# Order of matrix work around the row maxima, start-up loads, and the queue of the maximum rows in an attention and expert layer

**Trace summary.** How to read it: one execution, slowest core, us unless ns; L and a number is a source line. 1 busy time by engine, 2 the same in 40 slices (tenths; PEclk the granted TensorE clock), 3 DMA queues, 4 the chain that set the end, 5 groups by cost and what they waited for, 6 DMA issues and landing times.

```text
span 837.0 us, 14471 instructions
## 1 busy us (share of the span) xinstructions
PE 775.1 (93%) x4972; PEld 259.4 (31%) x4972; DVE 697.8 (83%) x1322; ACT 604.3 (72%) x797; POOL 388.1 (46%) x531
## 2 busy tenths in 40 slices
PE   6886999999999999989999999999999999999975
PEld 3221222223233333323233333323233323333324
DVE  3686788999988989999988989998999999999303
ACT  2312778777788778878788778787787878787861
POOL 5324554235565547255566557242524242424352
PEclk9755999999999999999999999999999999999997
DMA  4253201453101211463101011453201010100110
GB/s 109 40 65 52 52 15 34 52 96 53 46 22 49 56 30 39 60 97 49 50 17 53 28 36 39 58 95 47 53 3 47 8 40 16 30 26 27 35 39 13
DMA packets 49624, 37.18 MB, mean 44 GB/s; under 512 B 20632, under 2 KB 42912, under 8 KB 49552
## 3 DMA queue, kind: packets, MB, share of 16 engines
q1 hardware_dynamic: 48634, 35.77, 21.7%
q10 hardware_dynamic: 918, 0.49, 0.3%
HBM read 15.16 MB, written 2.40 MB: 21 GB/s over the span
## 4 chain that ended last, share of the span: by engine, by line
PE 76%; DVE 12%; ACT 4%; issue 3%; DMA 2%; POOL 1%; SPq 1%; DVEq 0%; ACTq 0%; POOLq 0%
PE ps_o L1175 26%; PE ps_m L1055 18%; PE ps_s L1140 14%; DVE mx L940 9%; PE ps_s L1123 8%; ACT prob L811 3%; PE ps_s L1098 2%; DMA q_st<-ms_t 2%; PE ps_s L978 1%; PE ps_s L1106 1%; PE ps_m L1183 1%; ACT rc L779 1%; PE ps_s L970 1%; PE ps_s L1005 1%; PE ps_s L1113 1%
## 5 line engine op out<-in xcount | busy, mean ns | idle before, releaser
L940 DVE TENSOR_REDUCE mx<-ps_m 128x1 f32<-128x512 f32 x1024 | 638.6, 682 | 67.6 <-PE ps_m L1055 67.1
L811 ACT ACTIVATE prob<-ps_s 128x1024 f32<-128x1024 f32 x512 | 504.1, 1022 | 51.0 <-PE ps_s L1140 36.4
L1055 PE MATMUL ps_m<-k_st,q_st 48*128 48x512 bf16 x1024 | 255.2, 393 | 26.9 <-DVE mx L940 25.9
L1175 PE MATMUL ps_o<-prob,v_ring 128*32 128x512 f32 x2048 | 273.0, 605 | 0.1
L1140 PE MATMUL ps_s<-q_st,k_st 51*128 51x512 bf16 x1024 | 222.3, 385 | 13.7 <-DMA q_st<-ms_t 7.6
L1055 PEld LDWEIGHTS ps_m<-k_st,q_st 48*128 48x128 bf16 x1024 | 73.2, 94 | 317.9 <-DVE mx L940 280.3
L650 POOL TENSOR_TENSOR zm<-z_t,oh_bc 128x1024 f32<-128x1024 f32 x30 | 86.3, 2899 | 19.4 <-DMA oh_bc<-max_rows 19.4
L1123 PE MATMUL ps_s<-ew_t,zm 128*128 128x128 f32 x480 | 86.4, 306 | 4.0 <-POOL zm L650 4.0
L658 POOL TENSOR_TENSOR x<-x,e_sb 128x256 f32<-128x256 f32 x45 | 32.7, 727 | 113.9 <-ACT e_sb L797 111.6
L797 ACT ACTIVATE e_sb<-ps_s 128x128 f32<-128x128 f32 x120 | 33.2, 277 | 71.5 <-PE ps_s L1123 70.0
L1123 PEld LDWEIGHTS ps_s<-ew_t,zm 128*128 128x128 f32 x480 | 65.0, 197 | 34.1 <-issue 20.5
(11 more groups left out here) (130 smaller groups left out, 470.8 us busy)
## 6 DMA issues: line engine op xcount, KB each, us to landing
oh_bc<-max_rows SPq DMA_DIRECT2D x15, 512.0 KB, 3.8
q_st<-split_sb SPq DMA_DIRECT2D x96, 64.0 KB
k_st<-split_sb SPq DMA_DIRECT2D x48, 128.0 KB
rc<-rc SPq DMA_DIRECT2D x48, 64.0 KB, 2.0
xres<-in_L_attn_x SPq DMA_DIRECT2D x32, 64.0 KB, 2.3
out<-x SPq DMA_DIRECT2D x31, 64.0 KB, 2.1
a_raw<-o_sb SPq DMA_DIRECT2D x60, 32.0 KB
a_rden<-rden_t SPq DMA_DIRECT2D x15, 128.0 KB
```

Of the source, the lines that this page charges most:

```text
L811: nc.scalar.activation(prob[:, s % SLOTS, :, :].rearrange("p a q -> p (a q)"), src[:, :], ACT.Exp, scale=SCALE).then_inc(s_sfree, 1)
L940: nc.vector.tensor_reduce(mx[:, hq % 2, j, a, tile, half_k:half_k + 1], src[:, :], AX.X, ALU.max).then_inc(s_mfree, 1)
L1055: mm(to[:, :], q_st[rows, par, half, 2 * hg + a, tile * P:(tile + 1) * P], k_st[rows, par, 2 * hg + a, half_k * HALF:(half_k + 1) * HALF], ...
L1175: ins = mm(ps_o[i * CG:(i + 1) * CG, :], v_ring[:, g % 2, tile, i, :], prob[:, (v + i // 2) % SLOTS, i % 2, :], start=tile == 0, stop=tile ...
```

**Timings so far.**

| | before |
|---|---|
| time, median of 3 runs | 839.01 us (838.88 to 839.82) |
| profiled execution: time, span | 838.88 us, 837.0 us |
| busy: TensorE, VectorE, ScalarE, GpSimd | 93%, 83%, 72%, 46% |
| shares of the chain of waits: all TensorE; VectorE's maxima (L940); ScalarE | 76%; 9%; 4% |
| first projection matmul (weights, L985) waits until | 7.15 us, for the load of the q and k biases |
| granted TensorE clock, 25 to 100 us; 100 to 700 us | about 0.66; 1.00 |

**Task.**

```python
q = q * cos + _rotate_half(q) * sin
k = k * cos + _rotate_half(k) * sin
attn = jnp.einsum('abhqd,abhkd->abhqk', q, k) * scale
attn = jax.nn.softmax(attn, axis=-1)
out = jnp.einsum('abhqk,bhkd->abhqd', attn, v)
...
scores = jnp.einsum('bsh,eh->bse', x, gate_w)
chosen = jnp.argmax(scores, axis=-1)
onehot = jax.nn.one_hot(chosen, gate_w.shape[0], dtype=x.dtype)
expert_out = jnp.einsum('bsh,efh->bsef', x, expert_w)
return x + jnp.einsum('bsef,bse->bsf', expert_out, onehot)
```

**Modification.** In even turns from turn 28 on, TensorE does the maximum block j=0 after the scores, right ahead of the lump, where it did it ahead of them. ScalarE, which makes the rows' copy, also issues their two DMAs, in place of SyncE. At the start the bias load has a semaphore and two small matmuls of its own, behind the first tokens; the projections of q's second half go from ahead of the first picks into turns 1 and 3; the last 12 stacking loads of batch 0 start at turn 21, one a turn. The layer norm, transposes, projections and rotations of later batches are moved to other turns, so that mostly one piece falls in one turn.

```diff
+T_LATE_Q, T_LATE_QK = T_ROWS + 2, (1, 3)
...
-    turns = {"load": (-96,), "stats": (-32, -31, -30, -29), "root": (-27,), "xn": (-25, -13), "xt": (-19, -11, 1, 7),
-             "qk": (-3, 13, 25, 55), "turned": (-2, 14, 26, 56), "rope": (2, 19, 39, 61), "split": (8, 28, 51, 71), "v": (45, 53, 57, 61), "stack": (76,)}
+    turns = {"load": (-96,), "stats": (-44, -38, -30, -22), "root": (-15,), "xn": (-13, -10), "xt": (-7, -5, 25, 27),
+             "qk": (-3, 13, 29, 45), "turned": (-2, 14, 30, 46), "rope": (1, 19, 39, 54), "split": (7, 22, 51, 71), "v": (57, 59, 61, 77), "stack": (76,)}
...
-             ("rope", 0): 33, ("split", 0): 36, ("rope", 1): 39, ("split", 1): 42, ("qk", 2): 43, ("turned", 2): 44, ("rope", 2): 49, ("split", 2): 53}
+             ("rope", 0): 33, ("split", 0): 36, ("rope", 1): 39, ("split", 1): 42, ("qk", 2): 43, ("turned", 2): 44, ("rope", 2): 49, ("split", 2): 53, ("qk", 3): 55, ("turned", 3): 56, ("rope", 3): 61}
...
+    yield "biases",
...
-    yield "late qk", 0
...
+        if t in T_LATE_QK:
+            yield "late qk", 0, T_LATE_QK.index(t)
...
+                eng.dma_start(q_st[rows, b % 2, half, :, :], split_sb[heads, 0, Q_PARTS[r], half * HALF:(half + 1) * HALF]).then_inc(s_stack[b % 2] if b or not half else s_stack0, 16)
+
+        def stacked(b):
+
+            return 16 * (LOADS * (b // 2 + 1) - (EACH if b % 2 == 0 else 0))
...
-            sp.dma_start(b_cols[:, :], qkv_b[0:2 * D].rearrange("(c p) -> p c", p=P), allow_slow_non_contiguous=True).then_inc(s_wqkv, 16)
-            sp.wait_ge(s_wqkv, 32)
+            sp.dma_start(b_cols[:, :], qkv_b[0:2 * D].rearrange("(c p) -> p c", p=P), allow_slow_non_contiguous=True).then_inc(s_bqk, 16)
+            sp.wait_ge(s_wqkv, 16)
+            sp.wait_ge(s_bqk, 16)
...
-                hq = due(t, T_ROWS + 1, TURNS, HALVES)
-                if hq is not None:
-                    g, half = divmod(hq, 2)
-                    a = g % PER_BATCH * 2
-                    sp.wait_ge(s_sfree, S_AT["rows", hq] + 1)
-                    for j in range(PAIR):
-                        rows = SPLITS * 2 * UT
-                        sp.dma_start(q_st[j * ROW_TILE + STACK:j * ROW_TILE + SUMS, stack_of(g), half, a:a + 2, :],
-                                     ms_t[j * rows:(j + 1) * rows, hq % 2, :]).then_inc(s_mrow[hq % 2], 16)
...
-                    for at in [t - turn_of("stack", b)] if b else [2 * t, 2 * t + 1]:
+                    if b == 0:
+                        now = [2 * t, 2 * t + 1] if t < EACH else [2 * EACH + t - T_LATE_Q] if t >= T_LATE_Q else []
+                    else:
+                        now = [t - turn_of("stack", b)]
...
-            nc.scalar.activation(w_t[:, :, :].rearrange("p c d -> p (c d)"), src[:, 0:5 * P], ACT.Copy)
-            nc.scalar.activation(b_qk[:, :, :].rearrange("p a b -> p (a b)"), src[:, 5 * P:5 * P + 4], ACT.Copy).then_inc(s_sfree, 1)
+            nc.scalar.activation(w_t[:, :, :].rearrange("p c d -> p (c d)"), src[:, 0:5 * P], ACT.Copy).then_inc(s_sfree, 1)
...
+            src = filled_with("biases",)
+            nc.scalar.activation(b_qk[:, :, :].rearrange("p a b -> p (a b)"), src[:, 0:4], ACT.Copy).then_inc(s_sfree, 1)
...
+                act.wait_ge(s_sfree, S_AT["biases",] + 1)
...
-            late_qk(0)
...
+                if t in T_LATE_QK:
+                    a = T_LATE_QK.index(t)
+                    src = filled_with("late qk", 0, a)
+                    nc.scalar.activation(rc1[:, 0, a, :], src[:, 0:HALF], ACT.Identity, bias=b_qk[:, a, 0:1]).then_inc(s_sfree, 1)
...
+                    g, half = divmod(hq, 2)
+                    a = g % PER_BATCH * 2
+                    act.wait_ge(s_sfree, S_AT["rows", hq] + 1)
+                    for j in range(PAIR):
+                        rows = SPLITS * 2 * UT
+                        act.dma_start(q_st[j * ROW_TILE + STACK:j * ROW_TILE + SUMS, stack_of(g), half, a:a + 2, :],
+                                      ms_t[j * rows:(j + 1) * rows, hq % 2, :]).then_inc(s_mrow[hq % 2], 16)
...
-            mm(to[:, 4 * P:5 * P], w_nat[:, 2, :], ident, start=True, stop=True)
-            for a in range(2):
-                ins = mm(to[:, 5 * P + 2 * a:5 * P + 2 * a + 2], id_perm[:, a, :], b_cols[:, :], start=True, stop=True)
-            ins.then_inc(s_sfull, 1)
+            mm(to[:, 4 * P:5 * P], w_nat[:, 2, :], ident, start=True, stop=True).then_inc(s_sfull, 1)
...
+            to = fill_s("biases",)
+            pe.wait_ge(s_bqk, 16)
+            for a in range(2):
+                ins = mm(to[:, 2 * a:2 * a + 2], id_perm[:, a, :], b_cols[:, :], start=True, stop=True)
+            ins.then_inc(s_sfull, 1)
...
-            late_qk(0)
...
-                    pe.wait_ge(s_stack[par], 16 * LOADS * (b // 2 + 1))
+                    pe.wait_ge(s_stack[par], stacked(b))
+                if g == 1 and half == 1 and u == 0 and j == 1:
+                    pe.wait_ge(s_stack0, 16 * EACH)
...
             for t in range(END):
+
+                around = t >= T_PV and (t - T_PV) % 2 == 0
                 if t < UNITS:
-                    for j in (1, 0):
-                        max_of(t, j)
-
+                    max_of(t, 1)
+                    if not around:
+                        max_of(t, 0)
+
+                if t in T_LATE_QK:
+                    a = T_LATE_QK.index(t)
+                    project(fill_s("late qk", 0, a)[:, 0:HALF], 0, a, 1).then_inc(s_sfull, 1)
...
@@ -1141,6 +1167,8 @@
                                  q_st[rows, stack_of(g), half, 2 * hg + a, :], start=True, stop=True)
                         if j == 1:
                             ins.then_inc(s_sfull, 1)
+                if around and t < UNITS:
+                    max_of(t, 0)
```

More of the change, by code:

```diff
@@ L287, in layer_kernel @@
         ps_o = pb("ps_o", [P, HALF])
-        s_x, s_wqkv, s_tables, s_vb, s_rows, s_wtail = sem("x_loaded"), sem("qkv_w_loaded"), sem("tables_loaded"), sem("v_bias_loaded"), sem("tail_rows_loaded"), sem("tail_w_loaded")
+        s_x, s_wqkv, s_bqk, s_tables, s_vb, s_rows, s_wtail = sem("x_loaded"), sem("qkv_w_loaded"), sem("qk_bias_loaded"), sem("tables_loaded"), sem("v_bias_loaded"), sem("tail_rows_loaded"), sem("tail_w_loaded")
         s_ident, s_idbf, s_ones, s_onesl, s_vones = sem("ident_loaded"), sem("ident_bf_made"), sem("ones_made"), sem("ones_placed"), sem("v_ring_ones")
@@ L297, in layer_kernel @@
         s_prod, s_rope, s_hi, s_res, s_mid, s_lo = sem("rotary_products"), sem("rope_made"), sem("high_part"), sem("first_residue"), sem("middle_part"), sem("low_part")
-        s_stack = [sem("stack_loaded_even"), sem("stack_loaded_odd")]
+        s_stack, s_stack0 = [sem("stack_loaded_even"), sem("stack_loaded_odd")], sem("first_stack_late_q_loaded")
         s_turned = [sem("q_turned"), sem("k_turned")]
@@ L343, in load_stack @@
             else:
-                eng.dma_start(q_st[rows, b % 2, half, :, :], split_sb[heads, 0, Q_PARTS[r], half * HALF:(half + 1) * HALF]).then_inc(s_stack[b % 2], 16)
+                eng.dma_start(q_st[rows, b % 2, half, :, :], split_sb[heads, 0, Q_PARTS[r], half * HALF:(half + 1) * HALF]).then_inc(s_stack[b % 2] if b or not half else s_stack0, 16)
+        def stacked(b):
+            return 16 * (LOADS * (b // 2 + 1) - (EACH if b % 2 == 0 else 0))
         def place_ones(eng, par):
@@ L445, in _ @@
                 for b in range(B):
-                    for at in [t - turn_of("stack", b)] if b else [2 * t, 2 * t + 1]:
+                    if b == 0:
+                        now = [2 * t, 2 * t + 1] if t < EACH else [2 * EACH + t - T_LATE_Q] if t >= T_LATE_Q else []
+                    else:
+                        now = [t - turn_of("stack", b)]
+                    for at in now:
                         if not 0 <= at < LOADS:
@@ L504, in _ @@
                 cols = slice(HALF, N)
-                pool.wait_ge(s_sfree, S_AT["late qk", qk] + 1)
+                pool.wait_ge(s_sfree, S_AT[("late qk", 1) if qk else ("late qk", 0, 1)] + 1)
                 for a, table in ((0, cos_t), (1, sin_t)):
@@ L540, in split @@
                 if n == 0:
-                    pool.wait_ge(s_stack[(b - 1) % 2], 16 * LOADS * ((b - 1) // 2 + 1))
+                    pool.wait_ge(s_stack[(b - 1) % 2], stacked(b - 1))
+                    if b == 1:
+                        pool.wait_ge(s_stack0, 16 * EACH)
                 rope, res = rc[:, qk, 0, :], rc[:, qk, 1, :]
@@ L706, in middle_first, with late_k @@
                 nc.scalar.activation(split_sb[:, qk, 1, 0:HALF], rc[:, qk, 1, :], ACT.Copy).then_inc(s_mid0, 1)
-            def late_qk(qk):
-                src = filled_with("late qk", qk)
+            def late_k():
+                src = filled_with("late qk", 1)
+                act.wait_ge(s_sfree, S_AT["biases",] + 1)
                 for a in range(2):
-                    ins = nc.scalar.activation(rc1[:, qk, a, :], src[:, a * HALF:(a + 1) * HALF], ACT.Identity, bias=b_qk[:, a, qk:qk + 1])
```

(13 more changed lines are left out.)

**Effect.** The edit cost 2.8% of the run time.

| | before | after |
|---|---|---|
| time, median | 839.41 us (838.88 to 839.86, 4 runs) | 863.16 us (861.02 to 863.61, 4 runs) |
| ratio, 95% interval | | 1.0278 (1.0259 to 1.0297) |
| span of the profiled execution | 837.0 us | 861.7 us |
| busy: TensorE, VectorE, ScalarE, GpSimd | 93%, 83%, 72%, 46% | 93%, 82%, 69%, 45% |
| first lump begins | 85.8 us | 77.8 us |

The change makes the kernel 2.8% slower. The first lump comes 8.0 us earlier and the 255 periods behind it take 32.7 us longer. A period is counted from the start of one lump (the eight products of probabilities and values) to the start of the next.

A forecast was written before the change was run, and what follows sets the result against it. In quiet turns the order of TensorE and VectorE work was taken as the limit, with neither engine full. 839 - 18 (quiet periods) - 9 (start) + 5 (ScalarE stalls) = 817 us, range 803 to 835.

The forecast's parts named there:

- The quiet loop: TensorE-VectorE loop in quiet turn pairs: 2.71 us falls to about 2.49 us, some 110 periods, about 18 us saved.
- Periods with other TensorE work: Periods where TensorE has other work: no such wait for the maximum reduction, so little gain; no size given.
- ScalarE's issues: ScalarE issuing 64 row DMAs: a stall of 0.1 to 0.2 us in each of 32 halves, about 5 us lost.
- the start: Before the first lump: most of TensorE's 6.66 us wait goes, other reordering saves 2 to 3 us, together about 9 us.
- The way to the other side: Issuing blocks ScalarE; TensorE waits about 1.2 us for score banks 32 times, 38 us, ending near 850 us; slower: 0.12.

**Why the prediction was wrong.**

The main cause: the change moved a block of TensorE's maximum work from ahead of the scores, where in most periods it cost nothing, to behind them, where it costs its full 0.21 us. With the rows issued by SyncE, this move alone takes the kernel from 827.2 us to 853.5 us; with ScalarE issuing, from 841.9 us to 863.2 us. The second cause is ScalarE's time in issuing DMAs, 14.7 us without the move and 9.7 us with it. The rest of the change gave about 11 us, so that 863.2 us came out against 839.4 us before; 817 us had been forecast.

1. *The quiet loop goes from 2.71 to about 2.49 us, worth 18 us.* The mechanism was right, the count was not. The trace shows 2.49 us, but 60 periods fell by 0.15 to 0.3 us, 13 us in sum. The forecast had divided the reductions' share of the chain by one reduction and got 110 periods; in the chain before, only 46 periods hold a single one, and the rest stand several to a period or ahead of the first lump.
2. *Periods with other TensorE work have no wait for the maxima and gain little.* This is the step that failed: they lose. Where an expert piece (or a projection or a transpose) goes through the two-bank score ring, the second scores of that period wait until ScalarE has copied it out. Before, the pair of maxima ran in that gap, its two blocks side by side in 0.22 us (`510.94 0.22 PE ps_m L1055 x2` in the chain before, between two pairs of scores). Taking one block out of the gap frees nothing: the other takes 0.22 us alone, and the copy ends only then. Behind the scores the moved block lengthens the period, from 2.72 to 2.93 us with an expert piece; 97 periods grew by 0.1 to 0.5 us, 20.5 us in all. Two runs show that the copy holds the scores by itself. With both blocks moved behind the scores, side by side, nothing is left in the gap, TensorE waits there for the copy, the period is the same to 0.01 us, and the kernel took 852.5 us. With ScalarE's copy then cut to 8 columns these periods fell by 0.10 us and the kernel to 842.3 us. So rejoining the blocks there is no cure. What a shorter copy alone would do in the kernel after, where the lone block fills the gap, was not run. The forecast read one period from the chain and took the others as neutral.
3. *About 5 us for ScalarE's issues, 0.1 to 0.2 us in each of 32 halves.* The mechanism was right, the size was not: 14.7 us. One issue took 0.73 us, and the exponentials stood 1.65 us behind two. With ScalarE's issuing alone, every second period behind a copy of the maximum rows rose by 0.8 us on average: an expert piece followed at once and waited for a score bank that the delayed exponential had not freed (0.47 us there, 0.71 us in the kernel after). The other 16 rose by 0.2 us on average; in 14 of them TensorE had the gate products of the choice of experts to do meanwhile.
4. *About 9 us at the start, most of the 6.66 us wait for the first rows among them, by a queue of their own and 12 loads put behind them.* The first lump did come 8.0 us earlier, but the wait for the rows only fell to 4.45 us, and the queue did nothing for it: the first rows landed 8.72 us after ScalarE had issued them, and 6.9 to 8.0 us after SyncE had, in the kernels that give the issuing back to it (11.0 us before). With the queue and the order both undone the first lump still came 7.3 us earlier than before. More of the gain came ahead of the rows, as the first maxima began at 28.8 us in place of 33.4 us. Then 3.7 us went back in the first eight periods. TensorE's granted clock was at its half level, 1.2 GHz, from 56 to about 86 us in both kernels, so the kernel after had its first two lumps there, 1.86 us each where the later ones take 1.00 us. In the other kernels the clock rose between 77 and 89 us, so a few microseconds of the start are not the change's.
5. *The way to the other side: ScalarE blocked, TensorE waiting 1.2 us 32 times, 850 us.* It named the smaller cause. Alone it gave 841.9 us; the larger one, the place of the maxima, was not among the rivals at all.

TensorE was busy for 93% of the span in both kernels, so the share told nothing of this loss. The busy time did: the same 4972 matmuls took 775.1 us before and 802.1 us after.

The Trainium skill, "Trainium Kernel Development and Optimization", section Key Constraints, says that DMAs issued from several engines run on the same 16 DMA engines, and that issuing from several only saves the sequencer's issue time. The trace agrees: the first rows landed no sooner from ScalarE's queue, and what moved was the issue time, 0.73 us for each DMA, to an engine that also computes.

**What to carry to other kernels.**

Before moving work across an instruction that waits, look at that instruction in every kind of period, not only in the one that the chain shows as a loop: work that stands ahead of a wait can be free there and cost its full length behind it. Of two operations that run side by side, one alone can take as long as both (0.22 us here), and taking the other out then frees nothing. A gain in the quiet periods (13 us here) has to be set against the busy ones, which were more. A DMA issued by a computing engine costs that engine its issue time, and the cost shows where the next work in its ring has no slack.

**What was not expected of the hardware.**

The small VectorE steps of the choice of experts took 0.17 us each in the loop before; in the kernel after, four of the fifteen one-hot comparisons there took 1.00 us, and the products ahead of them (rnk) 0.6 or 1.05 us. The one before, from the timeline:

```profile
305.82 0.17 DVE L920 TENSOR_TENSOR onehot<-rnk,brnk 128x16 bf16<-128x16 f32 x1
```

One of the slow ones after, with GpSimd's work of that moment and TensorE's wait behind it:

```profile
455.82 1.16 POOL L550 TENSOR_TENSOR rc<-rc,split_sb 128x512 f32<-128x512 f32 x1
...
456.01 1.00 DVE L937 TENSOR_TENSOR onehot<-rnk,brnk 128x16 bf16<-128x16 f32 x1
...
457.67 0.39 PE L1075 MATMUL ps_m<-k_st,q_st 48*128 48x512 bf16 x1 [1.07 <-DVE mx L957]
```

The comparison and GpSimd's operation on other tiles end together, at 457.01 and 456.98 us, and TensorE then waits 1.07 us for the maxima. The moved pieces had brought the two side by side: the one-hot comparisons took 0.17 or 0.18 us throughout before, and the slowest of them 0.94 to 1.00 us in every kernel that has the pieces moved.

The Trainium skill, "SBUF — State Buffer", section Who interferes with whom, says that a VectorE instruction with two inputs in SBUF contends with a GpSimd instruction that reads SBUF, and that the later one is held up. The trace agrees for this comparison, which reads two tiles and took 1.00 us in place of 0.17 us; the reduction between such steps, with one input, kept its 0.17 us in both kernels. It does not agree for every operation: beside GpSimd's TENSOR_SCALAR, which reads x_sb (`404.03 6.25 POOL L525 TENSOR_SCALAR xn<-x_sb,mv,rstd 128x128 f32<-128x128 f32 x8`), the product at 405.98 us and the comparison at 406.39 us, with two inputs each, kept 0.18 us.

Right behind this wait the granted clock fell (stretch in us, then its length, busy time of PE, PEld, DVE, ACT and POOL, PEclk, DMA share, GB/s):

```profile
452.00:458.00 6.00, 4.93 (x33) 1.53 (x32) 5.58 (x12) 3.64 (x5) 5.63 (x7) 1.00 0.02 2
458.00:461.60 3.60, 3.60 (x19) 1.22 (x18) 2.69 (x5) 2.21 (x3) 0.89 (x1) 0.53 0.34 107
```

For 3.6 us it was at 0.53 on average, about its half level of 1.2 GHz. After a wait of 1.50 us of the same kind, at 311.63 us, it stayed at 1.00, so no rule comes out of this. The pieces were not moved apart in a run of their own, so what this costs in all was not measured. Part of it is in the cost of the moved block: with SyncE issuing, 6.6 us of the 26.3 us lie in the four periods behind the slow comparisons, which are slower with the block moved (0.98 to 1.00 us against 0.44 to 0.95 us); the granted clock fell behind two of these as well.
